# The end of a cross-attention and spline-FFN kernel: norms from one statistics pass, signs from turned rows, keys by TensorE, limits in four banks

## The diff under test

For the last batch, VectorE takes one statistics pass for each tile; GpSimd raises two columns to the power minus one half, which gives the factor of the first norm and that of both norms together. The rows normed without gamma and beta are turned by TensorE, and ScalarE takes the signs of the turned blocks with gamma and beta as its per-partition scale and bias. TensorE multiplies the signs with a table of weighted slope signs and so forms the keys that rank the tiles; VectorE subtracts the tie order and takes the maximum. The chosen slice is multiplied with its gamma and added to its beta, which TensorE fetches by the one-hot. ScalarE forms x + x1 in place of GpSimd. The table of limits is split into a high and a low part side by side; the limits of the 32 token tiles go to four banks, and the first four spline rows are fetched ahead of them. The first deltas are released singly. ScalarE forms the one-hot of cells from the fifth token tile on. The last output projections wait for the first of their two heads only, and turns of earlier one-hots stand between them.

```diff
+        wkey = ssb[:, 0:2 * NT].rearrange("p (c w a) -> p c w a", w=2, a=NT // CLUSTERS)
+        signs = [mask[:, 2 * s:2 * s + 2, :].rearrange("p a n -> p (a n)").rearrange("p (c n) -> p c n", n=P)
+                 for s in range(2)]
...
+        def key_bank(t):
+            return (psA, psB)[t % 2]
+        def limit_bank(g):
+            return (psC, psB, psT, spare)[g]
+        stages_end = [(psS[0], psS[1]), (psS[0], psS[1]), (psC, psD), (psS[0], psS[1])]
+        first_of_deltas = [0, 1, 2, 3, 4, 6] + list(range(8, NTOK, 4))
...
+                        sp.wait_ge(s_ssd, 16)
+                        for i, v in enumerate((gamma.rearrange("(c p) -> p c", p=P),
+                                               beta.rearrange("(c p) -> p c", p=P),
+                                               ss_dram.rearrange("(c a) j -> (a j) c", a=8))):
+                            sp.dma_start(cols[:, i, :], v, allow_slow_non_contiguous=True).then_inc(s_cols, 16)
+                        sp.dma_start(gbt[0:NT, 0:SLICE], gamma.rearrange("(t j) -> t j", j=SLICE)).then_inc(s_cols, 16)
+                        sp.dma_start(gbt[0:NT, SLICE:2 * SLICE], beta.rearrange("(t j) -> t j", j=SLICE))\
+                            .then_inc(s_cols, 16)
                         sp.wait_ge(fullT, B * TN)
-                        sp.dma_start(gb_end, gamma_v).then_inc(s_gam, 16)
...
-            def end_rstd(t, j):
...
+            def end_rstd(t):
+                row = mv4[:, t, :]
+                pool.wait_ge(s_tile[t], 5)
+                pool.tensor_tensor(row[:, 4:6], row[:, 2:4], nhalf[:, :], ALU.pow).then_inc(s_trstd[t], 1)
+                pool.wait_ge(s_trstd[t], 1)
+                pool.tensor_scalar(row[:, 7:9], row[:, 4:6], row[:, 0:1], -1.0, ALU.mult, ALU.mult)\
+                    .then_inc(s_trstd[t], 1)
+                pool.tensor_scalar(row[:, 6:7], row[:, 4:5], 1.0, None, ALU.add).then_inc(s_trstd[t], 1)
 
             def end_select(t):
-                pool.wait_ge(s_tile[t], 17)
+                pool.wait_ge(s_tile[t], 7)
                 wide = oh4[:, t, :].rearrange("p (t a) -> p t a", a=1).broadcast_to([P, NT, SLICE])
-                pool.tensor_tensor(ends[t][2].rearrange("p (t j) -> p t j", j=SLICE),
+                pool.tensor_tensor(ends[t][2].rearrange("p (j t) -> p t j", j=SLICE),
                                    ends[t][1].rearrange("p (t j) -> p t j", j=SLICE),
                                    wide, ALU.mult).then_inc(s_tpool[t], 1)
-
...
+            c.do(pool.tensor_scalar(wkey[:, :, 0, :], sign_wide, 4096.0, None, ALU.mult))
+            block_wide = blk[:, 1:2, :].broadcast_to([P, DB, 8])
+            c.do(pool.tensor_tensor(wkey[:, :, 1, :], sign_wide, block_wide, ALU.mult))
...
-            end_rstd(0, 0)
...
+            for t in range(TT):
+                end_rstd(t)
+            for t in range(TT):
+                end_select(t)
...
-                if k % 4 == 0:
-                    pool.wait_ge(s_fd, k // 4 + 1)
+                if k in first_of_deltas:
+                    pool.wait_ge(s_fd, first_of_deltas.index(k) + 1)
...
+            def end_normed_first():
+                act.wait_ge(s_f, (NTOK - TT) * NF)
+                act.wait_ge(s_fpool, (NTOK - TT) * 3)
+                act.wait_ge(s_trstd[0], 2)
+                act.activation(ends[0][1], acc[:, 0, :], ACT.Identity, scale=mv4[:, 0, 5:6],
+                               bias=mv4[:, 0, 8:9]).then_inc(s_tw0, 1)
+            def end_sum(t):
+                if t == 0:
+                    act.wait_ge(s_z, 16 * (NTOK - TT))
+                act.wait_ge(s_trstd[t], 3)
+                act.activation(ends[t][0], acc[:, t, :], ACT.Identity, scale=mv4[:, t, 6:7],
+                               bias=mv4[:, t, 7:8]).then_inc(s_tz, 1)
             def end_sign(t):
-                act.wait_ge(s_tile[t], 11)
-                act.activation(ends[t][2], ends[t][1], ACT.Sign).then_inc(s_tsign, 1)
+                act.wait_ge(s_twt, t + 1)
+                if t == 0:
+                    act.wait_ge(s_cols, 80)
+                    act.wait_ge(s_sm, B * H * TT)
+                if t >= 2:
+                    act.wait_ge(s_key, t - 1)
+                for blk_ in range(DB):
+                    ps = stages_end[t][blk_ // 4]
+                    act.activation(signs[t % 2][:, blk_, :], ps[:, (blk_ % 4) * P:(blk_ % 4 + 1) * P], ACT.Sign,
+                                   scale=cols[:, 0, blk_:blk_ + 1], bias=cols[:, 1, blk_:blk_ + 1]).then_inc(s_tsign, 1)
+            def end_onehot_turned(t):
...
+            end_normed_first()
             end_sign(0)
-            onehot_turned(3, 4)
             end_sign(1)
-            onehot_turned(5, 6)
             end_sign(2)
+            onehot_turned(3)
             end_sign(3)
-            onehot_turned(7)
...
+            onehot_turned(4, 5, 6)
+            end_onehot_turned(0)
+            end_onehot_turned(1)
+            end_onehot_turned(2)
+            end_sum(0)
+            end_onehot_turned(3)
+            for t in range(1, TT):
+                end_sum(t)
+            for n, (lo, hi) in enumerate(((4, 8), (8, 16), (16, 24), (24, 32))):
...
+                c.do(dve.tensor_scalar(mv4[:, t, 3:4], mv4[:, t, 1:2], 1.0 + LN_EPS, LN_EPS * LN_EPS,
+                                       ALU.mult, ALU.add), wait=False)
+                assert c.n == 5
+            def end_normed(t):
...
                 dve.wait_ge(s_trstd[t], 1)
-                if t == 0:
...
+                dve.tensor_scalar(ends[t][1], acc[:, t, :], mv4[:, t, 0:1], mv4[:, t, 5:6], ALU.subtract, ALU.mult)\
+                   .then_inc(s_tw, 1)
 
             def end_choose(t):
                 c = ends_c[t]
-                dve.wait_ge(s_tpool[t], 1)
...
+                dve.wait_ge(s_key, t + 1)
+                c.do(dve.tensor_tensor_reduce(key[:, :], key_bank(t)[:, 0:NT], tie[:, :], -1.0, BIG,
+                                              ALU.add, ALU.min, kmax[:, :]))
+                c.do(dve.tensor_scalar(oh4[:, t, :], key[:, :], kmax[:, 0:1], None, ALU.is_equal))
+                assert c.n == 7
...
             def end_slice(t):
                 c, xk, hot = ends_c[t], xsl[:, (B - 1) * TT + t, :], oh4[:, t, :]
-                dve.wait_ge(s_tpool[t], 2)
-                c.do(dve.tensor_reduce(xk, ends[t][2].rearrange("p (t j) -> p j t", j=SLICE), AX.X, ALU.add))
+                c.do(dve.tensor_scalar(cand[:, 2, :], hot, 1.0, -BIG, ALU.subtract, ALU.mult), wait=False)
+                dve.wait_ge(s_tpool[t], 1)
+                c.do(dve.tensor_reduce(wsl[:, :], ends[t][2].rearrange("p (j t) -> p j t", j=SLICE), AX.X, ALU.add))
+                dve.wait_ge(s_gbs, t + 1)
+                c.do(dve.tensor_tensor(xk, wsl[:, :], spare[:, 0:SLICE], ALU.mult))
+                c.do(dve.tensor_tensor(xk, xk, spare[:, SLICE:2 * SLICE], ALU.add))
                 c.do(dve.tensor_reduce(mm[:, 0:1], xk, AX.X, ALU.min), wait=False)
-                c.do(dve.tensor_reduce(mm[:, 1:2], xk, AX.X, ALU.max), wait=False)
-                c.do(dve.tensor_scalar(cand[:, 2, :], hot, 1.0, -BIG, ALU.subtract, ALU.mult))
+                c.do(dve.tensor_reduce(mm[:, 1:2], xk, AX.X, ALU.max))
...
             add_tile(0)
             end_stats(0)
             add_tile(1)
             end_stats(1)
-            end_norm(0)
             add_tile(2)
-            end_scale(0)
+            end_normed(1)
+            end_stats(2)
             add_tile(3)
-            end_norm(1)
-            end_scale(1)
+            end_normed(2)
+            end_stats(3)
             end_choose(0)
-            end_stats(2)
+            end_normed(3)
             end_choose(1)
             end_slice(0)
-            end_norm(2)
-            end_scale(2)
-            end_stats(3)
+            end_choose(2)
             end_slice(1)
-            end_norm(3)
-            end_scale(3)
-            end_choose(2)
             end_choose(3)
             end_slice(2)
             end_slice(3)
...
+            c.do(dve.tensor_copy(tabs[:, 0:4], tab))
+            dve.tensor_tensor(tabs[:, 4:8], tab, tabs[:, 0:4].bitcast(F32), ALU.subtract).then_inc(s_lim, 1)
...
-                if g < 2:
...
+                if g == 0:
+                    dve.wait_ge(s_tz, TT)
+                    dve.wait_ge(s_cell, 1)
...
             place(0)
             pick(0)
             for k in range(NTOK):
-                if k + 1 < NTOK:
+                if 0 < k < NTOK - 1:
                     pick(k + 1)
                 total(k)
-                if k % 4 == 3:
...
+                if k + 1 in ends_of_deltas:
+                    deltas(first_of_deltas[ends_of_deltas.index(k + 1)], k + 1)
+                if k == 0:
+                    pick(1)
+                if k in (3, 9, 15):
+                    place((k + 3) // 6)
...
+            def project(ps, pair, half, t, split=None):
                 for i in range(2):
+                    if i == 1 and split is not None:
```

(191 more changed lines are left out.)

110 lines of the change are left out of this document (28 added, 82 removed).

## The program it belongs to

```python
x = x + attention(layernorm(x), ctx, seg, ...)          # 16 heads, then W_o
x1 = layernorm(x)                                       # first norm
xn = layernorm(x1) * gamma + beta                       # second norm
input_sigs = sign(xn)
cluster_scores = input_sigs @ cluster_sigs.T            # 8 clusters of 8 tiles
tile_scores    = input_sigs @ tile_sigs.T               # 64 tiles of 16 columns
tile_idx = argmax of tile_scores within the best cluster
x_slice = xn at the 16 columns of tile_idx
mn, mx = min and max of x_slice over ALL tokens of that tile
u  = clip((x_slice - mn) / (mx - mn + 1e-8), 0, 1 - 1e-6)
gi = int(u * 16)
delta = (bases[tile_idx, j, gi] + slopes[tile_idx, j, gi] * (u * 16 - gi)) * scale[tile_idx]
return x + x1 + scatter(delta)
```

## Baseline

| what | us |
|---|---|
| time, median of 3 runs | 3197.62 (3195.81 to 3199.93) |
| the profiled execution's own time | 3196.37 |
| its span in the profile | 3194.6 |
| TensorE busy | 3045.6 (95%) |
| VectorE busy | 2081.3 (65%) |
| ScalarE busy | 1493.5 (47%) |
| GpSimd busy | 715.9 (22%) |

### Profiler output for the unedited kernel

The page is one execution under the profiler, slowest core; times in us unless marked ns, Lnnn a source line. Parts: engine busy times, 40 slices in busy tenths (PEclk is TensorE's granted clock), DMA queues, the critical chain, the costliest instruction groups (busy, mean ns, idle before and its releaser), DMA issues.

```text
span 3194.6 us, 39949 instructions
## 1 busy us (share of the span) xinstructions
PE 3045.6 (95%) x13890; PEld 2378.9 (74%) x13890; DVE 2081.3 (65%) x4440; ACT 1493.5 (47%) x2907; POOL 715.9 (22%) x516
## 2 busy tenths in 40 slices
PE   7999999999999999999999999999999999999924
PEld 4888768887788867888688876888678886888722
DVE  2555647775577747777377764777467773777686
ACT  2655535553455535555255543555345552555411
POOL 5222241113211131110411113111311113111146
PEclk9999999999999999999999999999999999999955
DMA  6554544444544445444454444444454444544301
GB/s 207 195 177 163 178 172 166 133 136 150 195 129 138 140 159 195 134 134 132 156 191 142 142 155 167 145 139 142 146 179 142 142 132 152 188 142 139 120 27 4
DMA packets 170054, 473.34 MB, mean 148 GB/s; under 512 B 33136, under 2 KB 61424, under 8 KB 149248
## 3 DMA queue, kind: packets, MB, share of 16 engines
q1 hardware_dynamic: 164784, 469.91, 44.4%
q0 software_dynamic: 5072, 0.88, 0.6%
HBM read 369.84 MB, written 67.31 MB: 137 GB/s over the span
## 4 chain that ended last, share of the span: by engine, by line
PE 85%; DVE 6%; issue 3%; POOL 3%; ACT 1%; DMA 1%; SPq 0%; DVEq 0%; POOLq 0%; ACTq 0%
PE psC L1958 10%; PE psD L1951 10%; PE psE L1958 9%; PE psA L1882 8%; PE psT L1938 6%; PE psB L1891 5%; PE psA L1851 5%; PE psS L1919 4%; PE psD L1902 3%; PE psS L1925 3%; PE psS L1921 3%; PE psS L1920 3%; PE psS L1922 3%; PE psB L1851 3%; PE psA L1873 2%
## 5 line engine op out<-in xcount | busy, mean ns | idle before, releaser
L1049 ACT ACTIVATE exps_ring<-exps_ring,neg_max 128x512 f32<-128x512 f32 x512 | 370.8, 724 | 421.8 <-DVE neg_max L1330 421.1
L1330 DVE CUSTOM_DVE_ANT_0 exps_ring<-psS,mask 128x512 f32<-128x512 f32 x512 | 353.1, 690 | 289.3 <-PE psS L1925 283.9
L1060 ACT ACTIVATE probsT_hi<-psT 128x512 fp32r<-128x512 f32 x472 | 282.3, 598 | 337.8 <-PE psT L1938 336.0
L1055 ACT ACTIVATE exps_ring<-exps_ring,row_sum_inverse 128x512 f32<-128x512 f32 x512 | 369.6, 722 | 60.8 <-DVE row_sum_inverse L1336 60.8
L1342 DVE TENSOR_TENSOR probsT_lo<-psT,probsT_hi 128x512 fp32r<-128x512 f32 x472 | 323.8, 686 | 54.4 <-ACT probsT_hi L1060 52.8
L1958 PE MATMUL psC<-w_o_pair,attn_hi 128*128 128x512 f32 x1024 | 339.1, 412 | 7.9 <-issue 5.0
L1958 PE MATMUL psE<-w_o_pair,attn_hi 128*128 128x512 f32 x896 | 295.2, 410 | 0.0
L1938 PE MATMUL psT<-ident,exps_ring 128*128 128x128 f32 x1888 | 283.2, 272 | 5.6 <-DVE probsT_lo L1342 4.7
L1938 PEld LDWEIGHTS psT<-ident,exps_ring 128*128 128x128 f32 x1888 | 228.3, 140 | 76.6 <-issue 26.0
L1882 PE MATMUL psA<-q_c_hi,w_uq_ring 128*128 128x512 f32 x768 | 258.5, 391 | 0.0
L1958 PEld LDWEIGHTS psC<-w_o_pair,attn_hi 128*128 128x128 f32 x1024 | 178.3, 189 | 41.3 <-issue 10.0
(11 more groups left out here) (322 smaller groups left out, 6334.7 us busy)
## 6 DMA issues: line engine op xcount, KB each, us to landing
w_o_pair<-w_o_split SPq DMA_DIRECT2D x112, 1024.0 KB, 5.5
w_uq_ring<-w_uq_split SPq DMA_DIRECT2D x114, 384.0 KB, 3.7
w_uv_quad<-w_uv_split SPq DMA_DIRECT2D x29, 1024.0 KB, 5.0
w_uk_ring<-w_uk_split SPq DMA_DIRECT2D x114, 256.0 KB, 2.7
w_qr_sorted<-w_qr_split SPq DMA_DIRECT2D x29, 768.0 KB, 4.3
x_stage<-in_x_dram SPq DMA_DIRECT2D x32, 512.0 KB, 5.6
x_stage<-in_ctx_dram SPq DMA_DIRECT2D x32, 512.0 KB, 3.9
acc<-in_x_dram SPq DMA_DIRECT2D x32, 512.0 KB, 5.4
```

The costliest lines, as they stand in the source:

```text
L1049: act.activation(E[:, qt, :], E[:, qt, :], ACT.Exp, scale=-1.0, bias=mx[:, i % 2, qt:qt + 1], accum_out=rs[:, i % 2, qt:qt + 1]).then_inc( ...
L1055: act.activation(E[:, qt, :], E[:, qt, :], ACT.Copy, scale=ri[:, i % 2, qt:qt + 1]).then_inc(s_prob, 1)
L1330: dve.tensor_tensor_reduce(E[:, qt, :], psS[qt % 2][:, :], mask[:, qt, :], -SCALE, BIG, ALU.add, ALU.min, mx[:, i % 2, qt:qt + 1]).then_in ...
```

## Timing with the edit

New time over old: 0.9877, so faster.

The changed kernel takes 3158.04 us (median of 4 runs, 3156.37 to 3158.81) against 3197.55 us before (likewise the median of 4 runs, 3195.81 to 3199.93); the ratio is 0.9877, 95% interval 0.9864 to 0.9889. That is 39.5 us less. The prediction was 29 us less, 3168.5 us with a range of 3156 to 3183; the measured time lies 2 us above the lower end of that range.

The account below looks back on a forecast made before the run. The prediction took VectorE to bound the end after the last attention head, then GpSimd's scatters (floor 57.4 us). Earlier candidates 23 us plus limits 10 minus stalls 4 gave 29 us less: 3168.5 us, range 3156 to 3183.

Parts of the forecast that it names:

- VectorE sets the pace of the last four token tiles: After the last attention head, VectorE is busy 22.74 of 24 us shown; TensorE no longer sets the pace.
- the stage, put at 23 us: Last four tiles before the run limits: with VectorE's passes removed, the last candidates end 23 us earlier.
- the full-width passes that go: VectorE, four last tiles: second statistics, two scaling passes and score reduction removed, 20.6 us in all.
- TensorE's price: New work on TensorE in the last tiles: 32 turns at up to 0.42 us, plus 64 small matmuls, partly new waits.
- The limits, put at 10 us: Before the first scatter: fourth spline row ahead, matmuls halved, single deltas end its wait for 48 matmuls (10.23 us); saves 10 us.
- The stalls of the scatters: GpSimd's 32 scatters, started earlier: placing later groups stops VectorE about 3 us twice, so stalls grow by about 4 us.
- The rival: Last tiles: serial chain, some 23 us a tile, takes back 23 and 10 us, ends near 3206 us; chance of slower 0.03.

## Afterwards

### Why the prediction was right on the direction and the range, and short by a quarter

**The main cause.** The forecast said that VectorE sets the pace of the last four token tiles and that the change takes its instructions away. That held, but it is only part of the cause: the change also ends a hold-up of VectorE by GpSimd. The last stage, from the end of the last attention matmul to the turn of the run limits, shrank from 75.8 to 41.0 us. In the kernel before, leaving out VectorE's second statistics and scaling passes alone saved 16.1 us of the time; leaving out GpSimd's sign product and giving its sum of x and x1 to a ScalarE pass of the same size, with VectorE's instructions unchanged, saved 13.7; both together saved 29.8, three quarters of the 39.5 us.

**The step that failed: the stage, put at 23 us, is worth 34.** The forecast took 24 us in which VectorE was busy for 22.74, read them as work of its own and counted the full-width passes that go, 20.6 us. In the whole stage some 15 us of VectorE's 68.0 busy us were hold-ups by GpSimd, nearly all of them of short instructions: a 128x64 operation of 0.18 us took 2.36 us next to GpSimd's sum of x and x1. The change moves that sum to ScalarE and makes the sign product needless; without these two passes VectorE was busy 54.2 us with the same instructions, and the time fell by 13.7 us. The sign of it was in the rows: three groups of 64-element instructions with means of 1.27 to 1.43 us beside others of the same shape at 0.22 to 0.28.

**TensorE's price was too high.** The forecast took up to 0.42 us for a turn, the duration of a matmul that turns the run limits at half clock; 32 of these are 13 us. Eight turns in a row took 1.03 to 1.09 us, 4 us for all, and the new work stood mostly beside VectorE's. They ran with the granted clock at 1.00; no run shows a row of such turns at half clock, so the share of the clock in this is not known. But in the kernel before, at half clock, the second turn of the run limits starts 0.21 us after the first (3104.43 us), so the duration of one was no measure of their pace:

```profile
3104.64 0.42 PE L2158 MATMUL psB<-ident,run_min_max 128*64 128x128 f32 x1
```

**The limits, put at 10 us, are worth 3 to 4 at the end.** The forecast said that the first scatter waits for 48 limit matmuls (10.23 us), because the fourth spline row stands behind them in TensorE's program. It is the fifth row that stands there; its pick comes ahead of the fourth total in VectorE's program, and in the kernel before it waited 2.51 us. The path from the turn of the run limits to the first scatter did become 9.3 us shorter, 11.3 in place of 20.6, near the 10 of the forecast, but in part by luck: with the old limits put back into the changed kernel it is still 12.7 us, and with the deltas released in fours 15.6 us. And a good part of it came back as stalls: with the old limits put back the time rose by 4.0 us only.

**The stalls of the scatters were to grow by 4 us and grew by 5.8**, as forecast beside VectorE's later placings; VectorE's wait of 2.33 us for ScalarE's passes over the cells was not in the forecast. Releasing the first deltas singly does not help: with groups of four throughout the changed kernel took 3157.23 us, against 3158.04.

**The rival, a serial chain of turn, sign, key, choice, select and slice at half clock, 23 us a tile,** did not come: the turns of a tile took 1.0 us, the signs 2.9, the keys 0.55, the select 2.0 and the slice reduction 1.2. A trace of it is the 5.49 us that VectorE waits for the first gamma and beta, since TensorE fetches them only after the last tile's keys.

By the marks of the traces the stage gave 34.2 us for 23, the path to the first scatter 9.3 for 10, and the stalls took 5.8 for 4. The miss of 10.5 us is nearly all the stage. The range held by 2 us; the forecast gave no working for its lower end and had no term for the hold-up, so that it held is partly luck.

### What to carry to other kernels

A busy engine is not the same as an engine at work: before a stage's busy time is priced, look for groups whose mean is far above that of equal shapes, and for what another engine does at that moment. Moving a pass off GpSimd may then pay more on VectorE than on GpSimd itself. And a term is priced at the end it is to move: work removed ahead of the first of 32 equal steps pays only as far as the steps behind it are fed at their own pace.

### What the runs showed of the hardware that was not expected

The hold-up goes both ways. GpSimd's power on one element per partition takes 0.55 us, but 1.52 us where a scaling pass of VectorE with two inputs started 0.16 us before it (kernel before, timeline):

```profile
3060.38 0.55 POOL L890 TENSOR_TENSOR end_mean_var<-end_mean_var,minus_half 128x1 f32<-128x1 f32 x1 [2.59 <-DVE end_mean_var L1654]
...
3071.45 1.27 DVE L1672 SCALAR_TENSOR_TENSOR room_of_values<-room_of_values,end_mean_var,x_stage 128x1024 f32<-128x1024 f32 x1
...
3071.61 1.52 POOL L890 TENSOR_TENSOR end_mean_var<-end_mean_var,minus_half 128x1 f32<-128x1 f32 x1 [3.64 <-DVE end_mean_var L1667]
```

TensorE's granted clock is 0.71 for 3040 to 3045 us in the kernel before, between its two levels, after a stretch in which it was busy 3.88 of 5 us and a wait of 2.45 us for VectorE; in the kernel after, busy 5.00 and 4.89 of 5 us in the same stretches, it stays at 1.00, the higher level of 2.4 GHz. The wait is in the timeline of before, the rest in the windows view, first before, then after:

```profile
3041.81 1.02 PE L1958 MATMUL psC<-w_o_pair,attn_hi 128*128 128x512 f32 x2 [2.45 <-DVE acc L1643]
```

```profile
3035.00:3040.00 5.00, 3.88 (x16) 2.54 (x14) 4.72 (x11) 0.00 (x0) 1.65 (x2) 1.00 0.00 0
3040.00:3045.00 5.00, 3.19 (x8) 2.52 (x9) 4.89 (x9) 0.00 (x0) 0.55 (x1) 0.71 0.00 0
```

```profile
3035.00:3040.00 5.00, 5.00 (x25) 3.82 (x25) 3.65 (x9) 2.56 (x4) 1.21 (x3) 1.00 0.01 2
3040.00:3045.00 5.00, 4.89 (x26) 3.79 (x24) 4.70 (x14) 2.86 (x9) 1.68 (x4) 1.00 0.00 0
```

From 3055 us on it is 0.50 in both, 1.2 GHz. The higher clock goes with TensorE's shorter waits there; whether they are its cause was not tested, and how much of the 41.0 us stage it is worth was not measured.
